# Chunk outputs of a gated linear attention as 64x64x64 products in two parts, copied to SBUF by ScalarE

## What was changed

The state and the values are used in their 64-wide form. Each product of a chunk's outputs is 64x64x64 on a quarter of the array, 16 for the scores and 16 for the state; the heads of one half of the rows lie in one bank of `pO` and those of the other in the other, at the same place for each chunk. Half of the score products are in `first_outputs`; scores, query projections and merges follow, then `more_outputs` with the rest. ScalarE copies the outputs to SBUF (`heads`, the unused half of `S_mid`) and squares that copy; VectorE multiplies the copy. GpSimd scales the state in one half only. The transposes of the next sequence's norm move behind `more_outputs`.

```diff
@@ -139,6 +139,7 @@
         S_raw = sb("S_raw", [P, NC - 1, PAIRS, D])
         S_mid = sb("S_mid", [P, NC, PAIRS, P])
         aT = sb("aT", [P, 2, 2, R * C])
+        heads = S_mid[:].rearrange("p n a (u v) -> p u (n a) v", u=2)[:, 1, :, :]
         sq = sb("sq", [P, 2, 512])
         ss = sb("ss", [P, 2, 8])
         lnss = sb("lnss", [P, 2, 8])
@@ -219,6 +220,8 @@
 
         eight = [pA[0][:].rearrange("p a c -> p (a c)"), pA[1][:].rearrange("p a c -> p (a c)"), pJ[0][:], pJ[1][:],
                  pW[:], pT[:], pO[0][:].rearrange("p k v -> p (k v)"), pO[1][:].rearrange("p k v -> p (k v)")]
+
+        head_bank = pR[:, :, 0:4 * D]
 
         def sum_of(n, j):
             return eight[n % DEEP * 2 + j // NT][:, j % NT * HID:(j % NT + 1) * HID]
@@ -304,6 +307,8 @@
         a_ready = sem("a_ready")
         o_psum = sem("o_psum")
         sq_ready = sem("sq_ready")
+        heads_ready = sem("heads_ready")
+        first_psum = sem("first_psum")
         ss_ready = sem("ss_ready")
         lnss_ready = sem("lnss_ready")
         rs_ready = sem("rs_ready")
@@ -571,7 +576,7 @@
                         for h in range(2):
                             rows = slice(p * C, p * C + C)
                             last = mm(pR[h * D:(h + 1) * D, p, c * D:(c + 1) * D], kJ[rows, c, h * D:(h + 1) * D],
-                                      vJ[rows, c, h, p * D:(p + 1) * D], start=True, stop=True)
+                                      vJ[rows, c, h, 0:D], start=True, stop=True)
                 last.then_inc(upd_psum, 1)
 
             def scores(i, c):
@@ -591,26 +596,48 @@
                                       qT[rows, p, n, :, :].rearrange("p r c -> p (r c)"), start=True, stop=True)
                 last.then_inc(a_psum, 1)
 
-            def outputs(i, c):
+            def intra(c, p, h, g, r, start):
+                rows = slice(p * C, p * C + C)
+                head = 2 * g + r
+                return mm(head_bank[r * C:(r + 1) * C, h, (p * 2 + g) * D:(p * 2 + g + 1) * D],
+                          aT[rows, c % 2, h, head * C:(head + 1) * C], vJ[rows, c, h, 0:D],
+                          start=start, stop=(c == 0), skip_group_check=True)
+
+            def inter(c, p, h, g, r):
+                rows = slice(h * D, h * D + D)
+                return mm(head_bank[r * C:(r + 1) * C, h, (p * 2 + g) * D:(p * 2 + g + 1) * D],
+                          qT[rows, p, c, 2 * g + r, :], S_mid[rows, c, p, 0:D],
+                          start=False, stop=True, skip_group_check=True)
+
+            def first_outputs(i, c):
                 pe.wait_ge(a_ready, i * NC + c + 1)
 
-                if c >= 2:
-                    pe.wait_ge(on_ready, i * NC + c - 1)
+                if c > 0:
+                    pe.wait_ge(heads_ready, i * NC + c)
                 else:
                     pe.wait_ge(raw_ready, i * (NC - 1) + NC - 1)
+                settle(pe)
+                for g in range(2):
+                    for r in range(2):
+                        for p in range(2):
+                            last = intra(c, p, 1 - p, g, r, g == 0)
+                last.then_inc(first_psum, 1)
+
+            def more_outputs(i, c):
+                pe.wait_ge(first_psum, i * NC + c + 1)
                 if c > 0:
                     pe.wait_ge(mid_ready, i * (NC - 1) + c)
-                o = pO[c % 2][:].rearrange("t (p g) (h v) -> t g h p v", p=PAIRS, h=2)
-                for h in range(2):
-                    for g in range(2):
-                        last = mm(o[:, g, h, :, :], aT[:, c % 2, h, g * P:(g + 1) * P], vJ[:, c, h, :],
-                                  start=(h == 0 and g == 0), stop=(c == 0), skip_group_check=True)
-                for p in range(PAIRS):
-                    for g in range(2):
-                        if c > 0:
-                            last = mm(pO[c % 2][:, 2 * p + g, :],
-                                      qT[:, p, c, 2 * g:2 * g + 2, :].rearrange("p r c -> p (r c)"),
-                                      S_mid[:, c, p, :], start=False, stop=True, skip_group_check=True)
+                settle(pe)
+                for g in range(2):
+                    for r in range(2):
+                        for p in range(2):
+                            last = intra(c, p, p, g, r, False)
+                if c > 0:
+                    for p in range(PAIRS):
+                        for g in range(2):
+                            for r in range(2):
+                                for h in range(2):
+                                    last = inter(c, p, h, g, r)
                 last.then_inc(o_psum, 1)
 
             def out_transposes(i, c):
@@ -646,17 +673,18 @@
                 scores(i, 0)
                 project_queries(i, 1, range(1, 2))
                 for c in range(NC):
-                    outputs(i, c)
+                    first_outputs(i, c)
                     if c == 1:
                         project_queries(i, 1, range(3, 4))
-                    if more and c == 2:
-                        norm_transposes(i + 1, routed)
                     if c % 2 == 0 and c + 2 < NC:
                         scores(i, c + 2)
                     if c == 0:
                         project_queries(i, 1, range(2, 3))
                     if c in (3, 5, 7):
                         merge_heads(i, (c - 3) // 2, more)
+                    more_outputs(i, c)
+                    if more and c == 2:
+                        norm_transposes(i + 1, routed)
                     if c > 0:
                         out_transposes(i, c - 1)
                     if routed and c == (3 if more else 2):
@@ -881,13 +909,18 @@
                         came = slice(odd * C, odd * C + C)
                         for p in range(PAIRS):
                             goes = slice(p * C, p * C + C)
-                            a(tiles[goes, :, odd, :, p * D:p * D + D],
+                            a(tiles[goes, :, odd, :, 0:D],
                               pA[g][came, :, :].rearrange("p t (q h d) -> p t q h d", h=2, d=D)[:, :, p, :, :],
                               ACT.Copy).then_inc(v_ready, 1)
 
             def squares(i, c):
                 act.wait_ge(o_psum, i * NC + c + 1)
-                a(sq[:, c % 2, :], pO[c % 2][:].rearrange("p k v -> p (k v)"), ACT.Square)\
+                if c >= 2:
+                    act.wait_ge(on_ready, i * NC + c - 1)
+                a(heads[:, c % 2 * 8:c % 2 * 8 + 8, :].rearrange("p (h k) d -> p h k d", h=2),
+                  head_bank.rearrange("p h (k d) -> p h k d", d=D), ACT.Copy).then_inc(heads_ready, 1)
+                act.wait_ge(heads_ready, i * NC + c + 1)
+                a(sq[:, c % 2, :].rearrange("p (n d) -> p n d", d=D), heads[:, c % 2 * 8:c % 2 * 8 + 8, :], ACT.Square)\
                     .then_inc(sq_ready, 1)
 
             def head_scale(i, c):
@@ -1188,9 +1221,10 @@
                     last_norm(i, HALVES[0])
                 dve.wait_ge(rs_ready, i * NC + c + 1)
                 v.tensor_tensor(
-                    on[:, c % 2, :, :].rearrange("p k (h d) -> p (k h) d", d=D),
-                    pO[c % 2][:].rearrange("p k (h d) -> p (k h) d", d=D),
-                    wide(rs[:, c % 2, :].unsqueeze(2), P, 8, D), ALU.mult).then_inc(on_ready, 1)
+                    on[:, c % 2, :, :].rearrange("p k (h d) -> p h k d", d=D),
+                    heads[:, c % 2 * 8:c % 2 * 8 + 8, :].rearrange("p (h k) d -> p h k d", h=2),
+                    wide(rs[:, c % 2, :].rearrange("p (h k) -> p h k", h=2).unsqueeze(3), P, 2, 4, D),
+                    ALU.mult).then_inc(on_ready, 1)
 
             def merged(i, t):
                 merged_stats(i, t)
@@ -1523,17 +1557,11 @@
 
                 pool.wait_ge(step_ready, j + 1)
                 settle(pool)
-                g.tensor_tensor(own_step[:, :, 0:NC - 1, :], wide(step[:, :, 0:NC - 1].unsqueeze(3), P, PAIRS, NC - 1, 2),
-                                wide(own_half.unsqueeze(1).unsqueeze(1), P, PAIRS, NC - 1, 2), ALU.mult)\
-                    .then_inc(own_ready, 1)
-                pool.wait_ge(own_ready, j + 1)
-                settle(pool)
                 for c in range(NC - 1):
                     pool.wait_ge(raw_ready, j * (NC - 1) + c + 1)
                     settle(pool)
-                    g.tensor_tensor(S_mid[:, c + 1, :, :].rearrange("p a (h v) -> p a h v", h=2),
-                                    wide(S_raw[:, c, :, :].unsqueeze(2), P, PAIRS, 2, D),
-                                    wide(own_step[:, :, c, :].unsqueeze(3), P, PAIRS, 2, D), ALU.mult)\
+                    g.tensor_tensor(S_mid[:, c + 1, :, 0:D], S_raw[:, c, :, :],
+                                    wide(step[:, :, c].unsqueeze(2), P, PAIRS, D), ALU.mult)\
                         .then_inc(mid_ready, 1)
                     if c in after:
                         scatter(*after[c])
```

## The computation

```python
def _gla(q, k, v, g):          # q,k,v,g: [B,H,T,D], H = 16 query heads, D = 64
    def step(S, inp):
        qt, kt, vt, gt = inp
        S = jnp.exp(gt)[..., None] * S + kt[..., None] * vt[..., None, :]
        o = jnp.einsum('bhk,bhkv->bhv', qt, S)
        return (S, o)
...
rep = lambda x: jnp.repeat(x, H // HKV, axis=1)      # HKV = 4 heads of keys and values
o, _ = _gla(q, rep(k), rep(v), rep(gk))
var = jnp.mean(jnp.square(o), axis=-1, keepdims=True)
o = g_norm_weight * (o * jax.lax.rsqrt(var + EPS))
return o.reshape(b, t, H * D) @ Wo
...
x = x + _layernorm(attention(_layernorm(x)))
x = x + _layernorm(experts(_layernorm(x)))           # top 2 of 8 experts
```

## The kernel as it stood

| | before |
|---|---|
| time, median of 3 | 1213.24 us |
| profiled execution: time | 1217.3 us |
| profiled execution: span | 1215.5 us |
| TensorE busy, matmul | 1156.3 us, 95% |
| VectorE busy | 771.1 us, 63% |
| ScalarE busy | 651.4 us, 54% |
| GpSimd busy | 554.6 us, 46% |
| granted TensorE clock, mean | 0.98 |
| TensorE, VectorE, ScalarE busy from 20 to 700 us | 670.12, 539.51, 415.71 us of 680 |

### Its profile

One profiled execution on the slowest core, in us unless ns is written; L12 is line 12 of the kernel. 1 busy time (PEld: TensorE's weight loads), 2 busy tenths in 40 slices (PEclk: granted clock), 3 DMA queues, 4 the chain that ended last, 5 costly groups with the idle time before them and its releaser, 6 DMA issues.

```text
span 1215.5 us, 29645 instructions
## 1 busy us (share of the span) xinstructions
PE 1156.3 (95%) x9166; PEld 987.2 (81%) x9166; DVE 771.1 (63%) x2380; ACT 651.4 (54%) x1653; POOL 554.6 (46%) x686
## 2 busy tenths in 40 slices
PE   8999999999999999999999999399999999999895
PEld 5888878878888888888888888299999999988762
DVE  5777877887887887887787787333333333333337
ACT  4656656657557557547557555144444444443336
POOL 2344564564554664654654653333333333332226
PEclk9999999999999999999999999599999999999998
DMA  7010110110100101101100103143111111111434
GB/s 284 10 28 12 32 44 9 35 43 9 35 27 26 35 18 32 37 18 30 39 18 27 34 16 133 51 130 99 49 48 48 50 46 50 47 49 41 177 139 169
DMA packets 59676, 67.50 MB, mean 56 GB/s; under 512 B 6896, under 2 KB 49664, under 8 KB 59264
## 3 DMA queue, kind: packets, MB, share of 16 engines
q1 hardware_dynamic: 48720, 41.10, 10.8%
q0 software_dynamic: 8448, 17.45, 4.4%
q10 hardware_dynamic: 2480, 8.61, 2.2%
HBM read 37.98 MB, written 29.15 MB: 55 GB/s over the span
## 4 chain that ended last, share of the span: by engine, by line
PE 73%; DVE 13%; ACT 5%; issue 4%; DMA 3%; POOL 0%; DVEq 0%; ACTq 0%; SPq 0%; POOLq 0%
PE pO L779 9%; PE pJ L561 7%; PE pO L606 6%; PE pW L639 5%; PE pO L611 5%; PE pA L770 4%; PE pA L771 4%; PE pJ L770 4%; PE pJ L771 4%; PE pA L590 4%; PE pT L622 3%; PE pA L561 3%; PE pJ L532 2%; PE pA L539 2%; PE pJ L519 2%
## 5 line engine op out<-in xcount | busy, mean ns | idle before, releaser
L1658 POOL DMA_INDIRECT expert_out<-y,tail x136 | 130.1, 957 | 264.4 <-ACT y L1040 240.9
L890 ACT ACTIVATE sq<-pO 128x512 f32<-128x512 f32 x128 | 75.9, 593 | 156.8 <-PE pO L606 105.2
L606 PEld LDWEIGHTS pO<-vJ,aT 128*128 128x128 f32 x1024 | 127.9, 192 | 21.3 <-issue 18.8
L1569 POOL DMA_INDIRECT expert_rows<-x1n,rowi x120 | 120.3, 1002 | 48.5 <-issue 28.8
L606 PE MATMUL pO<-vJ,aT 128*128 128x128 f32 x1024 | 139.0, 279 | 0.9 <-DVE aT L1176 0.9
L779 PE MATMUL pO<-wdown_sb,vJ 128*128 128x128 f32 x1088 | 134.0, 277 | 0.0
L779 PEld LDWEIGHTS pO<-wdown_sb,vJ 128*128 128x128 f32 x1088 | 128.3, 194 | 0.0
L1437 DVE TENSOR_TENSOR vJ<-pA,kJ 128x256 f32<-128x256 f32 x136 | 57.6, 425 | 110.1 <-ACT kJ L1029 110.1
L1183 DVE TENSOR_REDUCE ss<-sq 128x8 f32<-128x512 f32 x128 | 86.4, 675 | 62.2 <-ACT sq L890 61.2
L611 PE MATMUL pO<-S_mid,qT 128*128 128x128 f32 x896 | 118.3, 275 | 0.0
L611 PEld LDWEIGHTS pO<-S_mid,qT 128*128 128x128 f32 x896 | 109.1, 192 | 0.0
(11 more groups left out here) (234 smaller groups left out, 2428.2 us busy)
## 6 DMA issues: line engine op xcount, KB each, us to landing
xt<-expert_rows SPq DMA_DIRECT2D x69, 130.0 KB, 2.2
xa<-x SPq DMA_DIRECT2D x16, 256.0 KB, 3.1
xr<-x SPq DMA_DIRECT2D x16, 256.0 KB, 2.9
after_attention<-x SPq DMA_DIRECT2D x16, 256.0 KB, 2.4
arena<-after_attention ACTq DMA_DIRECT2D x8, 512.0 KB, 3.6
expert_rows<-zeros SPq DMA_DIRECT2D x8, 390.0 KB
expert_out<-y,tail POOLq DMA_INDIRECT x136, 2.2
wgate_sb<-wgate SPq DMA_DIRECT2D x1, 2048.0 KB, 9.8
```

The lines of the kernel that those rows point to most:

```text
L606: last = mm(o[:, g, h, :, :], aT[:, c % 2, h, g * P:(g + 1) * P], vJ[:, c, h, :], start=(h == 0 and g == 0), stop=(c == 0), skip_group_che ...
L1569: g.indirect_dma_start(out=xs_dram, in_=x1n[:, k, t, :], in_offset=None, out_offset=bass.IndirectOffsetOnAxis(ap=rowi[:, k, t:t + 1], axis ...
L1658: g.indirect_dma_start(out=ys_dram, in_=y[:, k, :], in_offset=None, out_offset=bass.IndirectOffsetOnAxis(ap=tail[:, k, 1:2].bitcast(U32), ...
```

## Forecast, written ahead of the run

A sequence of about 46.3 us was taken as bound by TensorE, except some 13.8 us on VectorE and ScalarE. 3.0 less 1.1 less 0.8 gave 1.1 us per sequence, 17 us of 1213 over 16: 1197 us, range 1172 to 1226.

## On the chip

New time over old: 1.172, so slower.

The change makes the kernel slower: 1421.67 us, the median of 8 runs (1418.02 to 1424.01), against 1213.25 us for the kernel before (8 runs). The ratio is 1.172, 95% interval 1.170 to 1.173. That is 208.4 us, or 13.0 us for each of the 16 sequences; the forecast was 1197 us.

The account below looks back on a forecast made before the run.

Parts of the forecast that it names:

- The saving in products: TensorE, chunk outputs as quarter products: 0.6 us in place of 0.89, 0.6 us less per chunk, 3.0 us over five.
- The wait for the copy: First part of a chunk waits for ScalarE's copy: 0.8 us idle TensorE behind chunk 0, 0.3 behind chunk 1.
- The copy on the norm's path: VectorE stretch: copy lengthens the head norm's path by 0.6 us once or twice; stretch put at 0.8 us more.
- The rival named in the prediction: ScalarE copies late, TensorE can't run a chunk ahead: 2 us more per sequence, about 1228 us; slower by over 0.2%: 0.26.

Follow-up runs that it names:

- a version with 58 short products: Changed kernel with products of zeros before the scores in chunk 2 (26) and the merges in chunks 5 and 7 (16 each): 1421.50 us, ratio 1.172.

## Afterwards

### Why the prediction was wrong

**The main cause: the work put between the two parts of a chunk's outputs.** The change had each chunk's outputs computed in two parts and put scores, query projections and merges (the products with Wo) between them. The prediction counted 3.0 us less TensorE work per sequence, 1.1 us of waits for the copy and 0.8 us on the norm's path, and put the new order at nothing. This is the step that failed: the order costs 11.2 us a sequence and is most of the result. With only the old order put back in the changed kernel it took 1241.8 us, against 1421.7 with the new order and 1213.3 before the change, so 179.9 of the 208.4 us are the order's; with only the new order put into the kernel before, with its two banks and 128x128x128 products, it took 1359.0 us, 145 us more than before.

The mechanism is a queue in order that waits for the wrong thing. In chunk 2 the scores stand ahead of the second part; they need queries that VectorE writes only behind the norm of chunk 1, and that norm starts when chunk 1's outputs are done. Before the change 3.5 us of products stood between chunk 1's outputs and these scores (a query projection of 0.87 us, two blocks of transposes of 0.44 us each, the whole outputs of chunk 2 of 1.78 us), and the queries were ready 0.2 us before they were needed: no wait in the trace, and nothing to spare. Afterwards 0.8 us stood there (transposes of 0.44 us, a first part of 0.39 us), the copy made the norm 0.6 us longer, and TensorE stood for 2.83 us. The merges of chunks 5 and 7 wait in the same way 1.72 and 1.82 us for the transposed heads from ScalarE. All that time the second part, whose operands were ready, could not run, so the next norm began later, and ScalarE waited for outputs: from 100 to 700 us its copy waited 203.1 us for them, and 81.3 us with the old order. With only the merges put back the kernel took 1313.9 us, 107.8 us less than the changed kernel; putting the other moved pieces back too took away the remaining 72.1 us.

**The clock, which the prediction left out.** The granted clock was 1.00 in the whole attention stage before. Afterwards it fell to 0.50, 1.2 GHz, in or just behind the idle stretches and stayed there while TensorE worked on, for 13.6 us of the sequence looked at and about 10.7 of 59.5 us in the mean of the stage (0.91). With 14 products of zeros in the three idle places the clock stayed at 1.00 and the kernel took 1393.1 us, so at least 28.6 us are the clock's. Quarter products alone do not lower it: with them and the old order it was 1.00. The Trainium skill, page "TensorE: Matmul & The Clock Gate", section "What's actually happening", calls the throttled state the default that activity releases. The traces agree: in this stage the clock fell only in or just behind stretches in which TensorE stood idle, such as the 2.83 us ahead of the scores, and it stayed at 1.00 where zeros filled them. The clock may be worth more than 28.6 us: in a version with 58 short products the stretch from chunk 1 to the next state updates was 3.8 us shorter per sequence, but that kernel took 1421.5 us, as TensorE stood up to 2.6 us at the start of its loop. Half of the 13.6 us at the lower level is 6.8 us, and no version won as much: at full clock TensorE comes sooner to its other waits, as that of the gate products for their input, 9.2 us from 100 to 700 us in either version with zeros and 2.5 in the changed kernel.

**The saving in products was there, and slightly over-estimated.** Forecast was 0.6 us less per chunk, 3.0 us over five chunks; the trace has 0.39 and 0.39 us for the two parts and 0.51 for the state products in place of 0.89 and 0.89, so 0.49 us less, or 2.5 us. It bought nothing: one bank and the copy on the old products gave 1.021 times the time before, quarters with the same copy and old order 1.024, with overlapping intervals. From 100 to 700 us TensorE is busy for 37.3 us less with the quarters (542.5 for 579.8), but 24.9 us of waits are new in which the second part waits for its own first part to end, 0.25 us each time, and those for VectorE and ScalarE grow by 14.7 us (31.4 for 16.7).

**The wait for the copy was right behind chunk 0.** Forecast were 0.8 us of idle behind chunk 0 and 0.3 us behind chunk 1. Measured were 0.76 us behind chunk 0, where ScalarE starts the copy at once (504.57 us, 0.60 us long) and the next first part begins 0.1 us after it. Behind chunk 1 the number came out by luck: the 0.26 us there are the transposes waiting for the norm, which the forecast had not counted, and the first part behind them does not wait.

**The copy on the norm's path was forecast at 0.8 us a sequence, and this holds where it was placed.** On the kernel before, one shared bank and the copy cost 25.4 us, 1.6 us a sequence. Of this 0.84 us lie in the stretch that the forecast named, between the scores done in chunk 4 and the key projections (14.71 us in place of 13.87), with 0.3 us of it a wait at the bank. Most of the rest is a wait of 0.6 us for the queries in chunk 2, a place where the forecast had put nothing: the copy made the norm of chunk 1 longer, and the scores had only 0.2 us to spare. The multiply from SBUF took 0.70 us, not less than the 0.69 from PSUM.

**The rival named in the prediction was the wrong one.** It had ScalarE copy late and the shared region stop TensorE from running a chunk ahead, with 1228 us. Copy and single bank alone took 1239.2 us, but only 0.3 us a sequence of waiting at the bank, and the loss of the new order shows with two banks too.

What stays open: how the 180 us of the order divide between waits and clock, as no version held the clock without the extra instruction packets; why the order costs 180 us with the quarters and the copy and 145 without them; and copy and single bank were not tried apart.

### What to carry to other kernels

Before work is moved forward in an in-order queue, look for each moved piece at what it waits for, when that is produced, and how much work stood between the two; here a piece that had 3.5 us of cover and got 0.8 waited 2.8 us, and everything behind it waited too. If the work behind it is what the next such chain starts from, that chain starts late as well. A TensorE that was busy all the time also has its full clock to lose: the work behind an idle stretch can run at half rate (a merge in 3.78 us in place of 2.05). That is an upper bound, as part of the time comes back as other waits; here at least 28.6 us were the clock's.

### What the runs showed of the hardware

A TensorE loop with a few more products brought many more instruction packets. With the 14 products of zeros TensorE's records rose from the changed kernel's 14926 to 15374, 3%, and the packets of the instruction queue from 22 to 140, each 16 KB; with 58 shorter products (15854 records) they were 140 too. Over the 14 turns of the loop the rise is 8.4 packets or about 138 KB a turn, which fits a loop that is fetched again in every turn; the traces do not show which instructions the packets hold. With the 58 products TensorE stood up to 2.6 us where the loop starts, with nothing that it waited for in the trace. The Trainium skill, page "Runtime: NRT & Kernel Launch", section "Instruction fetch mechanics", gives TensorE an instruction memory of 128 KiB, refilled in blocks of 16 KiB. The packet size agrees; an estimate from that page's figures is eight blocks, and a loop body grown past them would fit the 8.4.

In the changed kernel 28 products of 64x64x64 for the state updates ran at 18.6 ns an instruction in one block of 1.04 us, and the 16 products on the state at 16 ns each (0.51 us for 32 instructions), but each of the two score parts at 24 ns (0.39 us for 16): cut in two, a block of quarter products loses part of its gain, and a second part that follows at once waits 0.25 us more for the first.
